# Tokens listed by one-hot products and gathered; the attention's output bias added on POOL

## The chip, the cores and the metric

The kernel runs on one core of a Trainium2 chip. The metric is the device time of one execution in microseconds (us), from the runtime's own measurement; several runs are given by their median. A profiled execution has a time of its own, and a span, from its first to its last instruction. The engines are PE (matrix products; PEld are its weight loads), DVE (vectors), ACT (activations), POOL (the general engine) and SP (which here only issues transfers).

## The reference, cut to what matters

6250 nodes of 256 numbers pass through a graph-attention layer over 100,000 edges, a dense two-layer network, and then a mixture of 8 experts of which each node takes 2. All numbers are float32.

```
xn  = layernorm(x)                      # then ln1 with gain and bias
out = edge_attention(...)               # softmax over the edges of each node
x1  = xn + alpha * (out @ Wo + bo)
x2  = x + x1 + beta * (gelu(ln2(x1) @ W1 + b1) @ W2 + b2)
xf  = layernorm(x2)
two = top_k(xf @ Wg + bg, 2)
y   = x2 + sum over e in two of (gelu(xf @ E1[e] + eb1[e]) @ E2[e] + eb2[e])
```

Each token is computed only by its own two experts here, so the routing stage must lay the tokens out expert by expert before the expert stage.

## The kernel before, in words

The nodes lie in 50 windows of 128 (49 hold tokens). The stages follow one another, each in a block of its own; a block ends with a barrier that every engine reaches after draining its queue. Inside a block each engine has its own program and waits on semaphores. The order of work is written out by hand; there is no planner.

`softmax_phase` (L721) works on DVE, mostly in long scans. Beside it POOL makes rows of zeros (L754) with the number of an unused output row in a 257th column (L757), and SP copies them over the whole table of slots, `slots_d`, in two transfers of 7,196 KB (L765).

`gather_phase` (L871) sums the weighted values of the edges into the windows: 248 units of four steps, in laps of four units. For each unit POOL works out each edge's place in its window (L933) and copies the exponents (L937); ACT makes three of the four 128x128 one-hot matrices by two activations (L913, L918); DVE makes the fourth (`pick`, L953), multiplies the values by the exponents (`weigh`, L946) and adds the sum of an earlier unit to its window (`add`, L961); PE does four products (L994). Rings are four deep. DVE's order within a unit is pick, weigh (of the next unit), add; at the beginning of a lap it also reads four window numbers into registers.

`attention_out_phase` (L999) goes through 25 pairs of windows. DVE divides by the softmax's sum (`divide`, L1068), PE turns the result (L1128), ACT copies it (L1102), PE multiplies it by Wo on top of a product of a row of ones with bo (L1139, L1141), ACT norms x (`h0`, L1112, two buffers), and DVE does alpha times the product plus h0 (L1079) and the statistics (L1083). POOL does nothing.

`ffn_phase` (L1157) is not touched.

`route_phase` (L1298) first works out the gates in 25 pairs of windows: ACT norms a pair into one of two buffers (`norm_pair`, L1389), PE turns it (L1509), DVE copies it (L1430), PE multiplies by Wg (L1519), DVE takes the 8 columns (L1434). Meanwhile SP loads the experts' weights and copies `acc`, the residual, to `out` (L1343 to L1351, in the order of its queue). Then DVE picks each token's two experts, PE counts the tokens of each expert (L1535), and DVE works out for each of the 98 columns (49 windows, two choices) the slot of each token (`place`, up to L1492). Then, window by window, ACT norms the window a second time with the token's number in column 257 (`norm_row`, L1401), and POOL sends its rows to the two slots of each token by two indirect transfers (`send`, L1370), in a ring of four.

`expert_phase` (L1539) goes through 56 pairs of tiles of 128 slots. SP loads a pair of the slots' table (L1569, ring of four); PE turns it (L1656); DVE copies it and the pair's first weights (`feed`, L1606, L1607); PE does the first products (L1666), ACT the gelu (L1638), PE the second products (L1677), DVE adds the bias (`take`, L1613), POOL adds the result to `out` by two indirect transfers that accumulate, at the token numbers in column 257 (`add`, L1588). An add waits until its own rows have landed, and only then may SP load into the buffer of that pair again:

```
pool.wait_ge(res_ready, n + 3)
...
pool.wait_ge(added, n * 32 + 32)
pool.sem_inc(left, 1)
```

## Time and profile before

| | us |
|---|---|
| median of three runs (lowest, highest) | 3107.79 (3104.19, 3113.05) |
| the profiled execution | 3098.65 |
| its span | 3096.4 |
| softmax stage, from and to | 1266 to 1383.5 |
| gather stage's products | 1399.8 to 1937.3 |
| attention output, first sum to last | 1955 to 2046.5 |
| dense network | 2051 to 2418 |
| routing: gates | 2418 to 2483.6 |
| routing: places, then sends | 2483.6 to 2648.2 |
| experts | 2648.2 to 3080 |

Busy over the whole span: PE 77%, DVE 57%, POOL 43%, ACT 36%. These shares are means over stages with different limits, so they say little here; each stage is read by itself. In a timeline a row is a run of like instructions of one engine: its start in us from the span's start, its length, the engine (with a q: its sequencer), the line, the operation, what it writes and reads, how many, and in brackets the idle time before it with what ended that. A product in float32 counts as two records on PE. A clock of 1.00 is 2.4 GHz, 0.50 is 1.2 GHz.

### The profile page before, as it was taken

Reading aid. Unit: us, or ns where it says so; the run is one execution under the profiler, and the core shown is the slowest. Engines: PE = TensorE matmul, PEld = TensorE weight load, DVE = VectorE, ACT = ScalarE, POOL = GpSimd, SP = SyncE. Lnnn points to the kernel's source line nnn. Section 1 sums busy time; section 2 is a strip of 40 time slices with the busy share of each in tenths; the row PEclk is TensorE's granted clock in tenths of the full one; section 3 lists DMA queues with packets and bytes.
Section 4 is the critical chain, followed back from the end, with each engine's and each line's share of the span. In section 5 each row is a group of like instructions: output and inputs, shape, how many; then the busy total and the mean of one; then the engine's idle time right before and its main releaser. Section 6 shows DMA issues by size and latency. Waiting matters only on the chain. (4 is left out here: it accounts for less than half of the span.)

```text
span 3096.4 us, 47642 instructions
## 1 busy us (share of the span) xinstructions
PE 2389.5 (77%) x9803; PEld 1824.4 (59%) x9804; DVE 1756.4 (57%) x2491; ACT 1116.6 (36%) x2450; POOL 1330.3 (43%) x1579
## 2 busy tenths in 40 slices
PE   2997777777777778318888888899999810799997
PEld 1655555554555555216666666568888810688886
DVE  6657667766667767888888888443333330122221
ACT  0223232323223323007777776333333412233332
POOL 2017777777777777104444444000000047244444
PEclk9998778788877777659999999999999655899999
DMA  5239999999999999926777877310000612244443
GB/s 135 95 120 345 341 342 343 338 341 342 340 342 343 339 341 343 255 59 205 243 243 242 242 242 235 92 36 17 17 20 17 212 58 104 55 69 68 71 69 54
DMA packets 479178, 597.13 MB, mean 193 GB/s; under 512 B 51539, under 2 KB 413094, under 8 KB 479032
## 3 DMA queue, kind: packets, MB, share of 16 engines
q0 software_dynamic: 87952, 247.12, 26.5%
q1 hardware_dynamic: 281249, 240.73, 26.3%
q10 hardware_dynamic: 109959, 109.07, 10.1%
q8 instruction: 8, 0.13, 0.0%
q14 instruction: 10, 0.08, 0.0%
HBM read 425.10 MB, written 171.66 MB: 193 GB/s over the span
## 5 line engine op out<-in xcount | busy, mean ns | idle before, releaser
L559 POOL DMA_INDIRECT x_or_keys<-kv_table,k_stage x832 | 787.2, 946 | 254.9 <-issue 228.2
L695 PE MATMUL q_ps<-r,onehotT 128*128 x1664 | 573.5, 506 | 98.7 <-ACT onehotT L627 98.3
L994 PE MATMUL sum_ps<-v_rows,onehot_v 128*128 128x264 f32 x1984 | 473.0, 392 | 81.8 <-issue 64.3
L695 PEld LDWEIGHTS q_ps<-r,onehotT 128*128 128x128 f32 x1664 | 400.6, 252 | 183.1 <-issue 114.8
L994 PEld LDWEIGHTS sum_ps<-v_rows,onehot_v 128*128 128x128 f32 x1984 | 363.4, 191 | 191.2 <-issue 112.8
L578 DVE TENSOR_TENSOR x_or_keys<-x_or_keys,ep_ps 128x1024 f32<-128x1024 f32 x208 | 253.5, 1219 | 250.3 <-DMA x_or_keys<-kv_table,k_stage 246.6
L1588 POOL DMA_INDIRECT out<-res_m,x_m x112 | 189.7, 1694 | 262.6 <-DVE res_m L1613 237.7
L946 DVE TENSOR_TENSOR v_rows<-v_rows 128x1024 f32<-128x1024 f32 x248 | 301.8, 1217 | 0.0
L633 ACT COPY k_stage<-src 128x4 int32 x204 | 39.4, 193 | 703.4 <-DVE x_or_keys L578 696.5
L585 DVE TENSOR_TENSOR x_or_keys<-x_or_keys,q_ps 128x1024 f32<-128x1024 f32 x208 | 252.6, 1215 | 67.7 <-PE q_ps L695 65.8
L913 ACT ACTIVATE far_v<-iota_row,place_v 128x128 bf16<-128x128 f32 x744 | 243.5, 390 | 107.7 <-POOL place_v L933 77.2
L679 PE MATMUL ep_ps<-we,ef 128*128 128x64 f32 x832 | 156.6, 318 | 148.7 <-DVE x_or_keys L578 132.2
L679 PEld LDWEIGHTS ep_ps<-we,ef 128*128 128x128 f32 x832 | 128.1, 221 | 212.1 <-issue 193.6
L590 DVE TENSOR_REDUCE scores<-x_or_keys 128x1024 f32 (+1 forms) x208 | 252.1, 1212 | 0.0
L1606 DVE COPY xT_m<-tp_m 128x512 f32<-128x512 f32 x56 | 38.7, 692 | 318.6 <-PE tp_m L1656 318.6
L933 POOL TENSOR_TENSOR place_v<-rel,first_key 128x4 f32 x248 | 165.0, 665 | 119.8 <-DVE onehot_v L953 57.3
L1357 POOL IOTA iota_p_r<- 128x1 f32 x1 | 0.1, 136 | 489.1 <-POOLq L1162 489.1
L1677 PE MATMUL y_ps_m<-expert_w,hT_m 128*128 x896 | 205.4, 383 | 3.7 <-issue 0.9
L1666 PE MATMUL h_ps_m<-xT_m,w_now 128*128 128x256 f32 x896 | 205.2, 383 | 2.9 <-DVE w_now L1607 2.9
L1666 PEld LDWEIGHTS h_ps_m<-xT_m,w_now 128*128 128x128 f32 x896 | 172.3, 193 | 26.8 <-DVE w_now L1607 1.8
L1677 PEld LDWEIGHTS y_ps_m<-expert_w,hT_m 128*128 128x128 f32 x896 | 166.3, 190 | 30.0 <-issue 9.7
L1275 PE MATMUL h_ps<-xT_f,w_f 128*128 128x256 f32 x800 | 178.9, 383 | 1.2 <-DVE xT_f L1210 1.2
(259 smaller groups left out, 3142.9 us busy)
## 6 DMA issues: line engine op xcount, KB each, us to landing
v_rows<-v_by_step SPq DMA_DIRECT2D x248, 512.0 KB, 4.3
v_by_step<-x_or_keys ACTq DMA_DIRECT2D x208, 512.0 KB
ef<-in_ef_t SPq DMA_DIRECT2D x832, 32.0 KB
slots_table<-zeros SPq DMA_DIRECT2D x2, 7196.0 KB, 45.6
x_m<-slots_table SPq DMA_DIRECT2D x56, 257.0 KB, 2.7
x_or_keys<-kv_table,k_stage POOLq DMA_INDIRECT x832
kv_table<-x_or_keys SPq DMA_DIRECT2D x50, 256.0 KB, 2.0
expert_w<-in_E SPq DMA_DIRECT2D x2, 4096.0 KB, 19.8
```

The costliest lines, as they stand in the source:

```text
L559: nc.gpsimd.indirect_dma_start(out=k[:, p, s, :], out_offset=None, in_=a.kv_d, in_offset=bass.IndirectOffsetOnAxis(ap=stage[:, p, s:s + 1] ...
L578: nc.vector.tensor_tensor(rows, rows, bcast(ep, [P, UNIT, HEADS, DH]), ALU.add).then_inc(ep_used, 1)
L585: nc.vector.tensor_tensor(rows, rows, q_ps[slot % 2][:].rearrange("p (s c) -> p s c", s=UNIT), ALU.mult).then_inc(q_used, 1)
L590: nc.vector.tensor_reduce(out=g.scores[:, bass.ds(n * UNIT, UNIT), :], in_=k[:, slot % BODY, :, 0:D].rearrange("p s (h d) -> p s h d", d=D ...
L679: last = nc.tensor.matmul(ep_ps[slot % 2][:, s * 2 * DH:(s + 1) * 2 * DH], ef[:, slot % BODY, s, :], we[:], start=True, stop=True)
L695: last = nc.tensor.matmul(q_ps[p % 2][:, s * D:(s + 1) * D], onehotT[:, p % 2, s, :], g.q[:, bass.ds(win, 1), :].rearrange("p o d -> p (o ...
L913: nc.scalar.activation(far[:, r % 2, s, :], g.iota_row[:], ACT.Abs, bias=place[:, r, s:s + 1], scale=-1.0).then_inc(far_ready, 1)
L946: nc.vector.tensor_tensor(rows, rows, bcast(v[:, r % RING, :, D:ACC][:, :, :, None], [P, UNIT, HEADS, DH]), ALU.mult).then_inc(weighted, 1)
L994: last = nc.tensor.matmul(sum_ps[r][:, 0:ACC], onehot[:, r, s, :], v[:, r, s, :], start=(s == 0), stop=(s == UNIT - 1))
L1588: nc.gpsimd.indirect_dma_start(out=a.out, out_offset=bass.IndirectOffsetOnAxis(ap=x[:, r, s, D:D + 1].bitcast(i32), axis=0), in_=res[:, r ...
L1666: last = nc.tensor.matmul(h_ps[f][:, 0:2 * P], w1[:, u, c * EH + f * P:c * EH + (f + 1) * P], xT[:, u, c, :], start=(c == 0), stop=(c == K ...
L1677: last = nc.tensor.matmul(y_ps[u][:, s * D:(s + 1) * D], hT[:, u, f, s * P:(s + 1) * P], g.w2[:, bass.ds(expert, 1), f, :].rearrange("p o ...
```

## The change

Softmax: the clearing of the slots' table goes, with its POOL and SP programs. Gather: ACT makes all four one-hot matrices of a unit; `pick` goes from DVE, and POOL no longer waits for it. Attention output: bo is copied to all partitions and multiplied by alpha once on DVE; POOL adds it to h0, and DVE's sum waits for POOL; PE's products of ones and bo go. Routing: SP stores the normed x of the gates, now in four buffers, to a table `xn_d`; the second norm and the sends go; DVE makes, for the tile (of 112) and the lane (of 128) of each token's slot, one-hot matrices in seven sets of 14, and PE sums their 98 products into a 128x112 table of token numbers; slots that are left empty get rows of zeros and of the unused outputs. Experts: POOL gathers the tiles from `xn_d` by these numbers, three pairs ahead, and adds by the same numbers; an add now waits for the landing of the pair before, not its own. The diff, cut to its core:

```diff
 def softmax_phase(nc, g, a):
...
-            nc.gpsimd.memset(zeros[:, :, 0:D], 0.0).then_inc(zeroed, 1)
-            for s in range(2):
-                nc.gpsimd.iota(zeros[:, s, D:D + 1].bitcast(i32), [[0, 1]], base=(TOKEN_WINDOWS + s) * P, channel_multiplier=1).then_inc(zeroed, 1)
...
-                sp.dma_start(a.slots_d.rearrange("(n s p) d -> p n s d", s=2, p=P)[:, :, s, :], bcast(zeros[:, s:s + 1, :], [P, PAIRS, D + 1])).then_inc(slots_cleared, 16)
-            sp.wait_ge(slots_cleared, 32)
 def gather_phase(nc, g, a):
...
-                    for s in range(BY_ACT):
+                    for s in range(UNIT):
                         nc.scalar.activation(far[:, r % 2, s, :], g.iota_row[:], ACT.Abs, bias=place[:, r, s:s + 1], scale=-1.0).then_inc(far_ready, 1)
                     act.wait_ge(summed, j + 1)
-                    act.wait_ge(far_ready, (j + 1 + RING) * BY_ACT)
-                    nc.scalar.activation(onehot[:, r, 0:BY_ACT, :], far[:, r % 2, :, :], ACT.Relu, ...
+                    act.wait_ge(far_ready, (j + 1 + RING) * UNIT)
+                    nc.scalar.activation(onehot[:, r, :, :], far[:, r % 2, :, :], ACT.Relu, ...
...
-                    pool.wait_ge(picked, j + 1)
...
-            def pick(j, r):
-                dve.wait_ge(placed, j + 1)
-                dve.wait_ge(summed, j + 1)
-                nc.vector.tensor_scalar(onehot[:, r % RING, BY_ACT, :], g.iota_row[:], place[:, r % RING, BY_ACT:UNIT], None, ALU.is_equal).then_inc(picked, 1)
...
-                    pe.wait_ge(picked, j + 1 + RING)
 def attention_out_phase(nc, g, a):
...
-            sp.dma_start(bo[:, 0, :], a.bo).then_inc(w_in, 16)
+            sp.dma_start(bo[:, 0, :], bcast(a.bo, [P, D])).then_inc(w_in, 16)
...
+            def add_bias(n, u, i, more):
+                pool.wait_ge(h0_ready, n + 3)
+                nc.gpsimd.tensor_tensor(h0[:, u, :, :], h0[:, u, :, :], bcast(bo[:], [P, 2, D]), ALU.add).then_inc(with_bo, 1)
...
-                dve.wait_ge(h0_ready, n + 3)
+                dve.wait_ge(with_bo, n + 1)
...
+            nc.vector.tensor_scalar(bo[:], bo[:], alpha[:], None, ALU.mult).then_inc(bo_ready, 1)
...
-                    nc.tensor.matmul(ps[u][:, s * D:(s + 1) * D], g.ones[:], bo[:, 0, :], start=True, stop=False)
 def route_phase(nc, g, a):
...
             sp.dma_start(a.out.rearrange("(w p) d -> p w d", p=P), g.acc[:, 0:OUT_WINDOWS, 0:D]).then_inc(y_out, 16)
+            sp.wait_ge(consts, 4)
+            sp.dma_start(xn_w[:, WINDOWS, :], zeros[:]).then_inc(zeros_out, 16)
+            def store(n, r):
+                sp.wait_ge(xn_ready, n + 1)
+                sp.dma_start(xn_w[:, bass.ds(n * 2, 2), :], xn[:, r, :, :]).then_inc(xn_out[r], 16)
+            with sp.Fori(0, WINDOWS // 8) as i:
+                for r in range(XR):
+                    store(i * XR + r, r)
+            store(WINDOWS // 2 - 1, 0)
...
-                    nc.gpsimd.indirect_dma_start(out=a.slots_d, out_offset=bass.IndirectOffsetOnAxis(ap=stage[:, r, k:k + 1], axis=0), in_=rows[:, r, :], in_offset=None).then_inc(sent[r], 16)
...
                 act.wait_ge(turned, n + 1)
+                act.wait_ge(xn_out[r], trip * 16 + 16)
...
-            def norm_row(w, r):
...
+            link(nc.vector.tensor_copy(tile_i[:], place[:]))
+            link(nc.vector.tensor_scalar(tile_i[:], tile_i[:], 7, None, ALU.arith_shift_right))
+            link(nc.vector.tensor_copy(tile_f[:], tile_i[:]))
+            link(nc.vector.scalar_tensor_tensor(lane_f[:], tile_f[:], -float(P), place[:], ALU.mult, ALU.add))
+            for n in range(SETS):
+                if n >= 2:
+                    dve.wait_ge(tokens_sum, n - 1)
+                cols = slice(n * SET, (n + 1) * SET)
+                nc.vector.tensor_tensor(in_tile[:, n % 2, :, :], bcast(g.iota_row[:, None, 0:TILES], [P, SET, TILES]),
+                                        bcast(tile_f[:, cols][:, :, None], [P, SET, TILES]), ALU.is_equal).then_inc(hot_tile, 1)
+                for k in range(SET):
+                    col = slice(n * SET + k, n * SET + k + 1)
+                    nc.vector.tensor_scalar(in_lane[:, n % 2, k, :], g.iota_row[:], lane_f[:, col], token[:, col],
+                                            ALU.is_equal, ALU.mult).then_inc(hot_lane, 1)
...
+            dve.wait_ge(tokens_sum, SETS)
...
+            for n in range(SETS):
+                pe.wait_ge(hot_tile, n + 1)
+                for k in range(SET):
+                    pe.wait_ge(hot_lane, n * SET + k + 1)
+                    last = nc.tensor.matmul(token_ps[:, 0:TILES], in_lane[:, n % 2, k, :], in_tile[:, n % 2, k, :], start=(n + k == 0), ...
+                last.then_inc(tokens_sum, 1)
 def expert_phase(nc, g, a):
...
-                sp.dma_start(x[:, r:r + 1, :, :], slots[:, bass.ds(n, 1), :, :]).then_inc(x_in[r], 16)
...
+            def gather(n):
+                r = n % RING
+                if n >= RING:
+                    pool.wait_ge(turned, n - RING + 1)
+                for s in range(2):
+                    nc.gpsimd.indirect_dma_start(out=x[:, r, s, :], out_offset=None, in_=a.xn_d,
+                        in_offset=bass.IndirectOffsetOnAxis(ap=g.token_of[:, tile:tile + 1], axis=0)).then_inc(x_in[r], 16)
+            def add(n):
+                if n >= 1:
+                    pool.wait_ge(added, n * 32)
+                    pool.sem_inc(left, 1)
+                pool.wait_ge(res_ready, n + 3)
+                for s in range(2):
+                    nc.gpsimd.indirect_dma_start(out=a.out, out_offset=bass.IndirectOffsetOnAxis(ap=g.token_of[:, tile:tile + 1], axis=0), in_=res[:, n % 2, s, :], in_offset=None, compute_op=ALU.add).then_inc(added, 16)
+            for n in range(RING - 1):
+                gather(n)
+            for n in range(PAIRS):
+                if n + RING - 1 <= LAST:
+                    gather(n + RING - 1)
+                add(n)
...
-                dve.wait_ge(left, n + RING - 1)
+                dve.wait_ge(left, n + 1)
```

## Rows read from the trace of the kernel before

**Rows 1.** Busy by stage: window, us, PE, PEld, DVE, ACT, POOL, clock, DMA, GB/s

```profile
2418.00:2483.60 65.60, 61.98 (x300) 61.49 (x300) 21.67 (x50) 27.07 (x50) 0.95 (x3) 0.50 0.77 246
```

**Rows 2.** Timeline, gather stage: start, length, engine, line, names, count, idle before

```profile
1712.64 0.43 DVE L961 TENSOR_TENSOR r<-r,sum_ps 128x264 f32 x1 [0.48 <-PE sum_ps L994]
...
1713.57 0.29 DVE L953 TENSOR_SCALAR onehot_v<-iota_row,place_v 128x128 f32<-128x128 f32 x1 [0.50 <-issue]
...
1713.77 1.22 DVE L946 TENSOR_TENSOR v_rows<-v_rows 128x1024 f32<-128x1024 f32 x1
1713.95 0.99 ACT L913 ACTIVATE far_v<-iota_row,place_v 128x128 bf16<-128x128 f32 x3
...
1715.09 3.80 PE L994 MATMUL sum_ps<-v_rows,onehot_v 128*128 128x264 f32 x16 [0.81 <-issue]
...
1715.49 0.97 ACT L913 ACTIVATE far_v<-iota_row,place_v 128x128 bf16<-128x128 f32 x3
...
1719.12 3.80 PE L994 MATMUL sum_ps<-v_rows,onehot_v 128*128 128x264 f32 x16 [0.23 <-issue]
```

**Rows 3.** Timeline, attention output: one pair of windows on PE and DVE

```profile
1959.66 0.69 PE L1139 MATMUL ps_o<-bo,ones 1*128 1x256 f32 x2
...
1960.29 1.13 PE L1141 MATMUL ps_o<-wo,attnT 128*128 128x256 f32 x4
...
1963.36 0.75 DVE L1079 SCALAR_TENSOR_TENSOR r<-ps_o,alpha,h 128x512 f32 x1 [1.34 <-PE ps_o L1141]
...
1963.47 0.69 PE L1139 MATMUL ps_o<-bo,ones 1*128 1x256 f32 x2
```

**Rows 4.** Timeline, POOL: a memset; the place beside DVE's product and clear of it

```profile
1266.44 0.53 POOL L754 MEMSET zeros<- 128x512 f32 x1 [10.13 <-POOLq L484]
...
1709.33 1.11 POOL L933 TENSOR_TENSOR place_v<-rel,first_key 128x4 f32 x1 [0.47 <-DVE onehot_v L953]
...
1715.13 0.20 POOL L933 TENSOR_TENSOR place_v<-rel,first_key 128x4 f32 x1
```

**Rows 5.** Source L765, the clearing of the slots: its two transfers' landing times

```profile
DMA to landing us min/median/max: 31.1/45.6/60.0
```

**Rows 6.** Timeline, routing: ACT's fifth pair, SP's copy of acc to out

```profile
2426.45 1.09 ACT L1389 ACTIVATE xn_r<-r,mv 128x256 f32 x2 [1.61 <-PE tp_r L1509]
...
2445.74 0.43 SPq L1351 DMA_DIRECT2D out<-r  x1
```

**Rows 7.** DMA issues, routing: count, KB each, us from issue to landing

```profile
out<-r SPq DMA_DIRECT2D x1, 6528.0 KB, 23.1
```

**Rows 8.** Timeline, routing: the last gates and the end of DVE's chain

```profile
2483.43 0.17 DVE L1434 COPY gs<-gate_ps 128x16 f32<-128x16 f32 x1 [1.40 <-PE gate_ps L1519]
...
2506.36 0.97 DVE L1490 TENSOR_TENSOR ran<-ran,hot 128x784 f32<-128x784 f32 x1
...
2508.95 0.21 DVE L1492 CAST place<-place_f 128x98 int32<-128x98 f32 x1
```

**Rows 9.** Timeline, the last send and the expert stage's first transposes

```profile
2633.66 0.96 POOL L1370 DMA_INDIRECT slots_table<-rows_r,stage_r  x1 [0.30 <-issue]
...
2648.19 1.12 PE L1656 MATMUL tp_m<-ident,x_m 128*128 128x128 f32 x4 [149.56 <-DMA x_m<-slots_table]
```

**Rows 10.** Source L1306, end of routing: POOL's drain, ns min/median/max, start

```profile
L1306 POOLq DRAIN  x1: 8063/8063/8063, 2636.5 to 2636.5; - x1
```

**Rows 11.** Page, part 5: costliest groups, POOL's gathers and adds (busy, mean ns)

```profile
L559 POOL DMA_INDIRECT x_or_keys<-kv_table,k_stage x832 | 787.2, 946 | 254.9 <-issue 228.2
...
L1588 POOL DMA_INDIRECT out<-res_m,x_m x112 | 189.7, 1694 | 262.6 <-DVE res_m L1613 237.7
```

**Rows 12.** Timeline, expert stage: the down products of three successive pairs

```profile
2761.53 3.32 PEld L1677 LDWEIGHTS y_ps_m<-expert_w,hT_m 128*128 128x128 f32 x16
...
2769.20 3.32 PEld L1677 LDWEIGHTS y_ps_m<-expert_w,hT_m 128*128 128x128 f32 x16 [0.30 <-issue]
...
2776.55 3.32 PEld L1677 LDWEIGHTS y_ps_m<-expert_w,hT_m 128*128 128x128 f32 x16
```

More of the change, by code:

```diff
@@ L967, in lap @@
                     if not (last_lap and r == RING - 1):
-                        pick(j + 1, r + 1)
                         weigh(i, j + 1, r + 1)
@@ L974, in _ @@
             dve.wait_ge(cleared, 2)
-            pick(0, 0)
             weigh(0, 0, 0)
@@ L1304, in route_phase @@
     HALF_E = EXPERTS // 2
-    RING = 4
     with ExitStack() as ctx:
@@ L1359, in _, with norm_pair @@
             nc.gpsimd.memset(ones[:], 1.0).then_inc(consts, 1)
[L1360 to L1380 removed]
+            nc.gpsimd.iota(token[:].rearrange("p (w k) -> p w k", k=2), [[P, W], [0, 2]], base=1, channel_multiplier=1,
+                           allow_small_or_imprecise_dtypes=True).then_inc(consts, 1)
+            nc.gpsimd.memset(zeros[:], 0.0).then_inc(consts, 1)
+            nc.gpsimd.iota(spare_row[:].rearrange("p (n s) -> p n s", s=2), [[0, TILES // 2], [P, 2]], base=W * P + 1,
+                           channel_multiplier=1, allow_small_or_imprecise_dtypes=True).then_inc(consts, 1)
         @block.scalar
         def _(act):
[L1384 removed]
+            def norm_pair(n, r, trip):
                 act.wait_ge(turned, n + 1)
+                act.wait_ge(xn_out[r], trip * 16 + 16)
                 for s in range(2):
                     w = n * 2 + s
[L1389 removed]
+                    last = nc.scalar.activation(xn[:, r, s:s + 1, :], g.acc[:, bass.ds(w, 1), 0:D], ACT.Identity,
                                                 bias=g.mv2[:, 1, bass.ds(w, 1)], scale=g.mv2[:, 0, bass.ds(w, 1)])
@@ L1393, in _ @@
             act.sem_inc(turned, 2)
-            with act.Fori(0, WINDOWS // 4) as i:
-                for u in range(2):
-                    norm_pair(i * 2 + u, u)
-            norm_pair(WINDOWS // 2 - 1, 0)
-            act.wait_ge(placed, 1)
-            def norm_row(w, r):
-                nc.scalar.activation(rows[:, r:r + 1, 0:D], g.acc[:, bass.ds(w, 1), 0:D], ACT.Identity,
-                                     bias=g.mv2[:, 1, bass.ds(w, 1)], scale=g.mv2[:, 0, bass.ds(w, 1)])
-                nc.scalar.copy(rows[:, r, D:D + 1].bitcast(i32), tokens[:, bass.ds(w, 1)])
-                nc.scalar.copy(stage[:, r, :], g.place[:, bass.ds(w * 2, 2)]).then_inc(row_ready, 1)
-            for r in range(RING):
-                norm_row(r, r)
-            with act.Fori(0, W // RING - 1) as i:
-                for r in range(RING):
-                    act.wait_ge(sent[r], i * 32 + 32)
-                    norm_row(i * RING + r + RING, r)
-            for w in range(W // RING * RING, W):
-                act.wait_ge(sent[w % RING], w // RING * 32)
-                norm_row(w, w % RING)
+            for r in range(XR):
+                act.sem_inc(xn_out[r], 16)
+            with act.Fori(0, WINDOWS // 8) as i:
+                for r in range(XR):
+                    norm_pair(i * XR + r, r, i)
+            norm_pair(WINDOWS // 2 - 1, 0, WINDOWS // 8)
         @block.vector
@@ L1499, in _, with turn @@
             link(nc.vector.tensor_copy(g.expert_row[:], of_pair[:]))
+            dve.wait_ge(tokens_sum, SETS)
+            sums = token_ps[:, 0:TILES]
+            link(nc.vector.scalar_tensor_tensor(spare_row[:], sums, 0.0, spare_row[:], ALU.is_equal, ALU.mult))
+            link(nc.vector.scalar_tensor_tensor(spare_row[:], sums, -1.0, spare_row[:], ALU.add, ALU.add))
+            link(nc.vector.tensor_copy(g.token_of[:], spare_row[:]))
         @block.tensor
         def _(pe):
-            def turn(n, u):
+            def turn(n, r):
                 pe.wait_ge(xn_ready, n + 1)
@@ L1525, in _ @@
             turn(0, 0)
-            with pe.Fori(0, WINDOWS // 4) as i:
-                for u in range(2):
-                    turn(i * 2 + u + 1, 1 - u)
-                    gates(i * 2 + u, u)
+            with pe.Fori(0, WINDOWS // 8) as i:
+                for r in range(XR):
+                    turn(i * XR + r + 1, (r + 1) % XR)
+                    gates(i * XR + r, r % 2)
             gates(WINDOWS // 2 - 1, 0)
@@ L1536, in _ @@
                                      start=True, stop=True).then_inc(counted, 1)
+            for n in range(SETS):
+                pe.wait_ge(hot_tile, n + 1)
+                for k in range(SET):
+                    pe.wait_ge(hot_lane, n * SET + k + 1)
+                    last = nc.tensor.matmul(token_ps[:, 0:TILES], in_lane[:, n % 2, k, :], in_tile[:, n % 2, k, :],
+                                            start=(n + k == 0), stop=(n == SETS - 1 and k == SET - 1))
+                last.then_inc(tokens_sum, 1)
 def expert_phase(nc, g, a):
```

125 lines of the change are left out of this document (47 added, 78 removed).

## The prediction

> **What bounds the kernel now.** I read the table of the stages first: one core, stages in sequence with a barrier between them, so each stage has its own bound and what a part of the change is worth is read inside its stage. The change touches five: softmax, gather, attention output, routing and experts. In the gates of the routing stage PE works at 1.2 GHz (clock 0.50) for the whole stretch although it is busy for 61.98 of 65.6 us, 300 records, 0.207 us each [rows 1]. I then read one lap (four units) of the gather stage in time order: PE runs two units in 3.80 us, stops 0.81, runs two more, stops 0.23: 8.64 us a lap [rows 2]. In the attention output PE is nearly without gaps, 3.81 us for a pair of windows, and DVE waits 1.34 in each [rows 3]. After the gates nothing works but POOL and ACT, who send 98 rows: from the cast of the places, which starts at 2508.95, to the experts' first transposes at 2648.19 are 139 us [rows 8, 9]. The experts are bound by PE, 7.67 and 7.35 us a pair by turns [rows 12].
>
> **The change, part by part.**
>
> *Softmax.* The clearing of the slots goes. Its transfers had landed 60 us after their issue at 1267 [rows 5], and the stage ran to 1383 on DVE's scans. Worth 0. It could gain only if a scan had waited for these bytes, and none reads them.
>
> *Gather (in the diff, not in its title).* DVE's fourth one-hot goes; ACT makes four instead of three. The chain behind each PE stop is: a unit ends, DVE adds its sums, picks, weighs, and PE may start the unit after next. The stop of 0.81: PE's two units end at 1714.28 (1715.09 less 0.81), so the first ended at 1712.38; add at 1712.64, registers read (0.50), pick at 1713.57, weigh at 1713.77, PE at 1715.09, 2.71 us, of which one unit (1.90) is PE's own work. The pick takes 0.20 of it, start to start [rows 2]. Without it that stop is 0.61 and the short one 0.03, the lap 8.24, saving 0.40 in each of 62 laps: 24.8 us. ACT is what could take this back. Its unit takes at least 1.54 (two runs of three, start to start) [rows 2]; four thirds of that is 2.05, or 8.2 a lap, which just fits, and the real cost is less since only some of it grows. ACT's results are made ahead of use (ring of four). The ends: 0 if ACT or POOL's place sets the pace, 64 if every PE stop went. I take 25.
>
> *Attention output.* Two bias products go from each pair on PE. Each holds 0.63 from its start to the next product's, so 3.81 falls to 2.55 [rows 3]. The other engines: DVE needs 3.81 less the 1.34 it waits, 2.47. POOL gets an instruction with two inputs of 128x512, which the trace does not show. Its low end is the memset of the same size, 0.53 [rows 4]; that moves one stream and this moves three, so the high end is 1.6; I take the middle, 1.1. It lies between ACT's norm and DVE's sum, with two buffers: hidden as long as it fits the pair. What threatens it: a POOL instruction that took 0.20 took 1.11 when DVE's product of two SBUF operands ran beside it, and ended with it [rows 4]. DVE's division in this stage is such an instruction. The Trainium skill's page "SBUF — State Buffer", section "Who interferes with whom", says that the two take turns, whichever starts first blocking the other fully; [rows 4] agrees for POOL as the loser, and the loser here may be DVE. The Trainium skill's page "GPSIMD Engine Reference", section "Elementwise — side-by-side cycle accounting", has POOL at 4497 ns for 2048 columns; an estimate from it is 1.1 us for 512. If the turns all fell on DVE, a pair would take 2.47 + 1.1 = 3.57; if POOL falls beside the sums and statistics (one SBUF operand) it takes nothing. I take 2.7, nearer to PE's 2.55 because POOL's norm becomes ready after DVE's sum, when DVE goes on to its statistics. DVE's sum now waits for POOL instead of ACT; behind it on DVE stand the statistics and the next division, and two pairs later ACT's norm, so a late POOL lengthens the pair only once it exceeds the two-buffer turn. Saving 1.1 for 23 pairs at full clock: 25 us; ends 6 and 29. The scaling of the bias by alpha (128x256) and its copy to all partitions cost some 0.3 at the start.
>
> *Routing, the gates.* ACT's normed pairs now have four buffers, each stored from SP's queue before it is used again. SP issues these stores only after its copy of acc to out, at 2445.74, which lands 23.1 us later, at 2468.8 [rows 6, 7]. Transfers of one queue land one after the other: the two clearings, issued 0.4 us apart, took 31.1 and 60.0 us [rows 5]. So store 0 lands at about 2469.9, and ACT's fifth pair, now at 2426.45 [rows 6], waits for it. **Cost 43.4 us**: PE's gates and DVE's copies are queued behind that pair, and the last gates move from 2483.43 to 2526.9 [rows 8]; the clock is already at its lower level. The other 20 pairs keep their pace: a store then lands within the 10 us of four pairs. The low end of this term is 0 (stores served beside the copy).
>
> *Routing, the list.* The places are ready at 2509.16 now, 2552.6 then [rows 8]. Added on DVE: four small casts, about 1 us; seven sets of one comparison over 1568 columns (twice the 0.97 of 784 columns [rows 8], 1.94) and 14 of 128 columns (0.20 each, the pick's spacing [rows 2]): 7 x 4.74 = 33.2; then 14 small ones at about the cast's 0.21, 3 us. PE adds 98 products of 112 columns, two records each: at the gates' 0.207 a record 40.6 us, half of that at the higher clock [rows 1]. The products are wider than the gates' 8 columns, so I expect the clock to rise and DVE to set the pace: 37 us in all, ends 37 and 45. Removed: the 98 sends, and the drain of POOL's queue behind them, 8.06 us [rows 10], since POOL issues no DMA here any more. Then a barrier of 0.5 and the first gather: two issues of 0.95 with 0.30 between, and a landing of at most 2.8 (the last send's issue at 2633.66 to the drain's start at 2636.5 [rows 9, 10]): 4.1. First transposes at 2552.6 + 37 + 0.5 + 4.1 = 2594, not 2648.19 [rows 9]: **54 us saved**, 43 fewer than without the stall.
>
> *Experts.* SP's loads become two gathers by POOL, 0.946 each [rows 11]; the adds stay (1.694 mean). With gaps of 0.3 POOL has 2 x 1.25 + 2 x 2.0 = 6.5 us a pair, under PE's 7.35. A load had to wait until the adds of four pairs earlier had landed; a gather waits only for the transposes. The alternating 7.67 against 7.35 [rows 12] is, as I read it, this late load; if it goes, up to 0.2 x 54 = 12 us. I take 8; ends 12 and minus 25 (POOL at 8 us a pair).
>
> **The sum.** 25 + 25 + 54 + 8 = 112. The profiled execution took 3098.65 us (span 3096.4), 9.1 under the median of the three runs, so 2986.7 against it and 2996 against the median.
>
> **Rivals.**
> *The stores slip past the copy.* The gates keep their time and the 43 us come on top: 2953. Against it: the two clearings landed in turn [rows 5]. Chance 0.13.
> *Turns and ACT.* DVE's division loses every turn to POOL in the attention output (3.57 a pair instead of 2.7, 20 us lost), and ACT, at 2.16 a unit, holds the gather lap where it is (25 lost): 2996 + 45 = 3041. For it: POOL's and DVE's turns [rows 4], and ACT's 2.05 against a unit of 2.06 [rows 2]. Chance 0.17. The first half is the rule of the Trainium skill's page "SBUF — State Buffer", section "Who interferes with whom"; the trace shows it for POOL waiting, not yet for DVE.
> *The experts turn to POOL's queue (slower than before).* An add may be issued only once that of the pair before has landed, and gathers now share its queue. If the second of a pair's two issues, some 2 us after the first, lands L later, a pair takes at least 2 + L. Today that wait fits into 7.35 [rows 12], so L is under 5.4. The three other parts gain 104 us; over 54 pairs that is 1.9 each, so the point is a pair of 7.5 + 1.9 = 9.4, L = 7.4. At L = 9 a pair is 11, 3.5 x 54 = 189 lost, and the time 3108 + 189 - 104 = 3193. Against it: the adds of today leave POOL idle for over half of each pair (262.6 us before 112 adds [rows 11]). Chance 0.06.
> *The change does not do what it says* would be a list that PE sets after all, at the lower clock, 8 us more: 3004, inside the forecast.
>
> **How the numbers follow.** The forecast, 2996, has 0.64 (its own range 2970 to 3022). The range of 2942 to 3045 takes in the first two rivals, 2953 and 3041, with a little for the unknown costs beyond them; it leaves out the slow case and the joint ends of several terms. A measurement of this kernel can tell 0.3% (9 us) from no change. Faster by more: the forecast and the first two rivals, 0.94, less 0.02 for losses that meet by chance near zero: 0.92. Within: 0.02. Slower: 0.06.
>
> **What would show it.** In the new profile: gather laps of about 8.2 us with PE's stops at 0.6 and near 0; ACT busy over 90% there; attention pairs of 2.6 to 2.8 and DVE's division no longer than now; ACT's fifth pair waiting some 43 us for a store, with its landing at 2470 on today's scale; the list in 37 us with DVE without gaps; no drain of 8 us; expert pairs near 7.4. It is wrong if the gates show no hole, if attention pairs stay above 3.3, or if POOL in the experts has no idle time.

## The result, and the profile after

The changed kernel took 2999.44 us (median of 4 runs, 2998.26 to 3002.87) against 3109.1 for the kernel before in the same series (4 runs, 3104.19 to 3113.05): a ratio of 0.965, 95% interval 0.9633 to 0.9667. Forecast were 2996 and a range of 2942 to 3045. That the time came within 3.4 us of the forecast is luck in part: the terms of the sum erred by up to 11 us, and the errors nearly cancel. Barriers stand between the stages, so each can be measured by itself, from the first transfer that SP issues in it (the experts from their first transposes) to that of the next:

| stage, us | before | after | difference | forecast |
|---|---|---|---|---|
| gather | 553.7 | 532.5 | -21.2 | -25 |
| attention output and dense network | 480.1 | 466.3 | -13.7 | -25 |
| routing | 229.9 | 178.1 | -51.8 | -54 |
| experts, to the end | 448.2 | 430.5 | -17.7 | -8 |
| sum | | | -104.5 | -112 |

The two profiled executions, 3098.65 and 2999.88, differ by 98.8: the stages ahead of the gather, 6.2 longer in the second, take some of the sum back (5.9 of it before the softmax, where nothing was changed; the softmax itself took 117.4 for 117.1, so the clearing was worth nothing). Untouched stages drift between executions (the attention output and the dense network took 506 us for 480 in the profile of e7 below, which is that of its longest run), which is why the stages are the better measure of the parts.

**Gather.** Timeline of one lap of the changed kernel.

```profile
1895.38 1.28 ACT L894 ACTIVATE far_v<-iota_row,place_v 128x128 bf16<-128x128 f32 x4 [0.48 <-POOL place_v L912]
...
1897.56 0.43 DVE L933 TENSOR_TENSOR r<-r,sum_ps 128x264 f32 x1 [0.48 <-PE sum_ps L963]
...
1898.53 1.23 DVE L925 TENSOR_TENSOR v_rows<-v_rows 128x1024 f32<-128x1024 f32 x1 [0.54 <-issue]
...
1899.86 7.63 PE L963 MATMUL sum_ps<-v_rows,onehot_v 128*128 128x264 f32 x32 [0.67 <-ACT onehot_v L899]
...
1908.14 7.63 PE L963 MATMUL sum_ps<-v_rows,onehot_v 128*128 128x264 f32 x32 [0.65 <-ACT onehot_v L899]
```

Four units now run without a stop where [rows 2] had two and two; one stop of 0.65 is left, and the lap is 8.28 us. The profile names ACT for that stop, but DVE's product ends just before it, and stood behind 0.54 of "issue", the reading of four registers. Which of the two it is, the experiments settle.

**Attention output.** Timeline of two pairs of windows.

```profile
1960.29 0.75 DVE L1058 SCALAR_TENSOR_TENSOR r<-ps_o,alpha,h 128x512 f32 x1 [1.56 <-POOL h L1029]
1961.13 1.27 POOL L1029 TENSOR_TENSOR h<-h,bo 128x512 f32<-128x512 f32 x1 [1.07 <-ACT h L1092]
1961.19 0.75 DVE L1062 BATCH_NORM_STATS2 st_o<-r  x2
...
1961.86 1.08 DVE L1047 TENSOR_TENSOR attn<-r,rs 128x512 f32 x1
...
1963.00 0.65 PE L1108 MATMUL tp_o<-ident,attn 128*128 128x128 f32 x4 [1.83 <-DVE attn L1047]
...
1963.69 0.59 ACT L1082 COPY attnT<-tp_o 128x512 f32<-128x512 f32 x1 [2.64 <-PE tp_o L1108]
...
1964.17 1.09 ACT L1092 ACTIVATE h<-xs_o,mv 128x256 f32<-128x256 f32 x2
...
1965.34 1.28 POOL L1029 TENSOR_TENSOR h<-h,bo 128x512 f32<-128x512 f32 x1 [2.95 <-ACT h L1092]
...
1966.85 0.75 DVE L1058 SCALAR_TENSOR_TENSOR r<-ps_o,alpha,h 128x512 f32 x1 [1.55 <-POOL h L1029]
```

PE, which was nearly without gaps [rows 3], now waits 1.83 in every second pair, and DVE waits 1.55 for POOL. Two pairs take 6.56 (1960.29 to 1966.85), 3.28 each, not 2.7. The chain is in the rows: sum, statistics, division, PE's turn, ACT's copy of it, ACT's norm, POOL's add, the next sum.

**Routing.** Timeline of the gates and the list.

```profile
2416.74 0.44 SPq L1338 DMA_DIRECT2D out<-r  x1
2417.22 18.13 SPq L1340 DMA_DIRECT2D xn_table<-zeros_r  x1
2435.73 24.64 SPq L1344 DMA_DIRECT2D xn_table<-xn_r  x13
2441.38 2.07 ACT L1375 ACTIVATE xn_r<-r,mv 128x256 f32 x4 [45.27 <-DMA xn_table<-xn_r]
...
2495.96 0.17 DVE L1404 COPY gs<-gate_ps 128x16 f32<-128x16 f32 x1 [1.40 <-PE gate_ps L1509]
...
2520.19 0.21 DVE L1463 CAST tile_i_r<-place_f 128x98 int32<-128x98 f32 x1
...
2521.23 1.79 DVE L1471 TENSOR_TENSOR in_tile<-iota_row,tile_f_r 128x1568 f32<-128x1568 f32 x1
2522.93 3.67 DVE L1475 TENSOR_SCALAR in_lane<-iota_row,lane_f_r,token_r 128x128 f32<-128x128 f32 x14
...
2526.53 1.78 DVE L1471 TENSOR_TENSOR in_tile<-iota_row,tile_f_r 128x1568 f32<-128x1568 f32 x1
...
2561.90 0.22 DVE L1489 CAST token_of<-spare_row 128x112 int32<-128x112 f32 x1
2563.45 1.02 POOL L1571 DMA_INDIRECT x_m<-xn_table,token_of  x1 [171.54 <-SPq L1542]
...
2567.59 1.12 PE L1654 MATMUL tp_m<-ident,x_m 128*128 128x128 f32 x4 [7.36 <-DMA x_m<-xn_table,token_of]
```

The hole is there: ACT's fifth pair waits 45.27 us for a store. The stage begins at 2389.49, so the pair starts 51.9 us into it; the forecast was 51.7 (2469.9 less 2418.25). A set of the list takes 5.30 (2521.23 to 2526.53), seven of them 37. No drain of 8 us [rows 10] stands ahead of the first gather.

**Experts.** Timeline, PE's loads of the down products of three pairs; then POOL's last drain, in the changed kernel and in the one before (the columns are count and shortest/median/longest in ns, and its start).

```profile
2750.64 3.32 PEld L1675 LDWEIGHTS y_ps_m<-expert_w,hT_m 128*128 128x128 f32 x16
2757.99 3.32 PEld L1675 LDWEIGHTS y_ps_m<-expert_w,hT_m 128*128 128x128 f32 x16
2765.33 3.32 PEld L1675 LDWEIGHTS y_ps_m<-expert_w,hT_m 128*128 128x128 f32 x16
```

```profile
L1542 POOLq DRAIN  x1: 2179/2179/2179, 2995.7 to 2995.7; - x1
```

```profile
L1544 POOLq DRAIN  x1: 6752/6752/6752, 3089.4 to 3089.4; - x1
```

But for one of 7.87 and the last two, every pair now takes 7.35, where [rows 12] has 7.67 and 7.35, and the last drain is 4.6 shorter, which nothing in the forecast covered.

### The profile page after: what moved, and what is told of

It is laid out like the page before. It is cut to its first block and busy times, and to the rows that moved or that the text cites. A ratio compares the mean times of both kernels' runs of the same rounds, so it can differ in the third digit from the quotient of the medians.

```text
span 2998.1 us, 46499 instructions
## 1 busy us (share of the span) xinstructions
PE 2366.3 (79%) x9899; PEld 1833.4 (61%) x9900; DVE 1753.8 (58%) x2355; ACT 1165.6 (39%) x2551; POOL 1360.0 (45%) x1617
## 5 line engine op out<-in xcount | busy, mean ns | idle before, releaser
L894 ACT ACTIVATE far_v<-iota_row,place_v 128x128 bf16<-128x128 f32 x992 | 314.0, 387 | 48.2 <-POOL place_v L912 27.8
L1585 POOL DMA_INDIRECT out<-res_m,token_of x112 | 187.0, 1670 | 96.8 <-DVE res_m L1611 74.1
L1571 POOL DMA_INDIRECT x_m<-xn_table,token_of x112 | 112.1, 1001 | 205.4 <-SPq L1542 171.5
L912 POOL TENSOR_TENSOR place_v<-rel,first_key 128x4 f32 x248 | 154.5, 623 | 111.6 <-ACT far_v L894 103.6
L899 ACT ACTIVATE onehot_v<-far_v,one_pv 128x512 f32<-128x512 bf16 x248 | 179.0, 722 | 8.0
## 6 DMA issues: line engine op xcount, KB each, us to landing
out<-r SPq DMA_DIRECT2D x1, 6528.0 KB, 23.3
```

The source lines that it names most:

```text
L894: nc.scalar.activation(far[:, r % 2, s, :], g.iota_row[:], ACT.Abs, bias=place[:, r, s:s + 1], scale=-1.0).then_inc(far_ready, 1)
L1585: nc.gpsimd.indirect_dma_start(out=a.out, out_offset=bass.IndirectOffsetOnAxis(ap=g.token_of[:, tile:tile + 1], axis=0), in_=res[:, n % 2, ...
```

## The experiments

The series shared runs of the kernel before, whose medians were 3102.5 to 3106.3. "After" is the changed kernel, 2999.44, from a series whose median of the kernel before was 3109.1. So a difference of a few us against it says little by itself; the stages say more.

### Routing: the order of a queue, or the transfer engines

**e1**, after with SP's stores first:

```diff
             sp.dma_start(bg[:], bcast(a.bg, [P, EXPERTS])).then_inc(w_in, 16)
-            sp.dma_start(g.w1[:].rearrange("p e (c n) -> p (e c) n", c=KC),
...
-            sp.dma_start(a.out.rearrange("(w p) d -> p w d", p=P), g.acc[:, 0:OUT_WINDOWS, 0:D]).then_inc(y_out, 16)
...
             store(WINDOWS // 2 - 1, 0)
+            sp.dma_start(g.w1[:].rearrange("p e (c n) -> p (e c) n", c=KC),
...
+            sp.dma_start(a.out.rearrange("(w p) d -> p w d", p=P), g.acc[:, 0:OUT_WINDOWS, 0:D]).then_inc(y_out, 16)
```

> The changed kernel with SP's queue in another order in the routing stage: the stores of the normed x come right behind the two small loads, and the experts' weights and the copy of acc to out come after the last store. My theory: store 0 lands late in the changed kernel (ACT's fifth pair waits 45 us) only because it stands in one queue behind 8 MB of weights, SP's 21 us of issuing the two expert biases and the copy. Then the hole in the gates goes: ACT's fifth pair starts within 4 us of the fourth, the routing stage falls from 178 to about 135 us, and the time from 2999 to 2956 (range 2953 to 2962). The copy, issued some 90 us after the stage's start, lands before the list is done at 130. Rival: the 16 DMA engines are what is short, so that the same bytes only move the wait: the stage then ends with SP's queue, at 160 us or more, and the time stays above 2980.

Measured: 2955.32 (2954.28 to 2958.39). The routing stage took 136.8 for 178.1. Its timeline, on ACT and SP:

```profile
2389.11 2.08 ACT L1375 ACTIVATE xn_r<-r,mv 128x256 f32 x4 [1.51 <-PE tp_r L1499]
...
2392.87 1.09 ACT L1375 ACTIVATE xn_r<-r,mv 128x256 f32 x2 [1.69 <-PE tp_r L1499]
...
2469.86 0.44 SPq L1349 DMA_DIRECT2D out<-r  x1
```

No norm waits for a store any more, and the copy, issued 85 us into the stage, ends unseen under the list.

**e2**, after with SP's order kept and the stores on ACT's queue:

```diff
-                sp.dma_start(xn_w[:, bass.ds(n * 2, 2), :], xn[:, r, :, :]).then_inc(xn_out[r], 16)
+                nc.scalar.dma_start(xn_w[:, bass.ds(n * 2, 2), :], xn[:, r, :, :]).then_inc(xn_out[r], 16)
```

> The changed kernel with SP's order kept (weights, biases, copy) but the stores of the normed x issued by ACT on its own queue, each right behind its norm. They now stand in no queue behind the copy, but share the 16 DMA engines with it and with the weights. If the order within the queue makes the hole, stores land within 10 us of their issue even beside the copy, the hole of 45 us shrinks to under 8, and the time is 2956 to 2965 (some us more than with the stores first on SP's queue, if at all, for 25 issues on ACT). If the shared engines make it, a store that runs beside the weights and the copy still lands 20 us or more after its issue, and the time is 2980 or more.

Measured: 2957.32 (2956.86 to 2959.3), the stage 138.7. From its DMA issues in that stage (KB each, median us to landing):

```profile
out<-r SPq DMA_DIRECT2D x1, 6528.0 KB, 30.9
xn_table<-xn_r ACTq DMA_DIRECT2D x25, 256.0 KB, 6.1
```

Sharing the transfer engines costs something: a store takes 6.1 to land for 2.1 in the changed kernel, the copy 30.9 for 23.3. But four buffers nearly cover 6.1, and the hole is gone: ACT waits for a store three times, 3.0 us in all. So the order within SP's queue made it, not the engines' rate.

The Trainium skill's page "DMA: Bandwidth & Descriptors", section "Issuing engines are not separate DMA queues", says that transfers of different issuing engines run on the same 16 DMA engines and interleave, and that a second issuer saves only the issuing time, usually small. The rows agree with the interleaving; the saving here was 42 us, since what stood first in the other queue no longer had to be waited for.

### Attention output: the loop, or the shared port

**e3**, after with ACT's norm ahead of its copy:

```diff
-                if more:
-                    take_turned(n + 1, 1 - u)
                 act.wait_ge(x_in[u], i * 16 + 16)
                 act.wait_ge(x1_ready, n + 1)
...
                 last.then_inc(h0_ready, 1)
+                if more:
+                    take_turned(n + 1, 1 - u)
```

> The changed kernel with two steps of ACT's program swapped in the attention output: the norm of x for pair n comes ahead of the copy of the turned pair n+1. My theory for the pair of 3.28 us (2.7 was forecast): the two-pair loop of 6.56 runs from DVE's sum over its statistics, its division, PE's turn, ACT's copy, ACT's norm and POOL's add to DVE's next sum, because the norm stands behind a copy that it does not need. With the norm first, norm and add run ahead of the loop: the pair falls to 2.55 to 2.8 us and the time by 12 to 18 us, to 2981 to 2987. Rival: the port that DVE and POOL share makes it (DVE's division takes 1.08 beside POOL's add where it takes 0.69 alone, every second pair). That is worth 0.4 in two pairs, so the pair then stays at 3.1 or more whatever ACT's order, and the time at 2994 or more.

Measured: 2982.68 (2980.9 to 2986.05), 16.8 less; the stage with the dense network 449.5 for 466.3. Its timeline:

```profile
1955.03 0.75 DVE L1058 SCALAR_TENSOR_TENSOR r<-ps_o,alpha,h 128x512 f32 x1 [0.45 <-PE ps_o L1120]
...
1956.78 0.69 DVE L1047 TENSOR_TENSOR attn<-r,rs 128x512 f32 x1
1957.17 1.43 POOL L1029 TENSOR_TENSOR h<-h,bo 128x512 f32<-128x512 f32 x1 [1.03 <-ACT h L1090]
...
1959.91 1.27 POOL L1029 TENSOR_TENSOR h<-h,bo 128x512 f32<-128x512 f32 x1 [1.31 <-ACT h L1090]
1960.07 0.75 DVE L1058 SCALAR_TENSOR_TENSOR r<-ps_o,alpha,h 128x512 f32 x1 [0.45 <-PE ps_o L1120]
```

Two pairs take 5.04 (1955.03 to 1960.07), 2.52 each, and DVE's sum waits for PE and not for POOL. The division keeps its 0.69.

**e4**, after without POOL's add (the result lacks alpha times bo):

```diff
-            pairs(pool, add_bias, 0)
...
-                dve.wait_ge(with_bo, n + 1)
+                dve.wait_ge(h0_ready, n + 3)
```

> The changed kernel without POOL's add in the attention output: alpha times bo is left out of the result, and DVE's sum waits for ACT's norm again. It bounds what the add costs. The two-pair loop loses POOL's 1.27 us, the wait behind it and the division's 0.4 extra: 4.8 us, less than PE's 5.1 for two pairs. So PE bounds the pair at 2.55, 18 us less in all: 2981. If that is also what the swapped order of ACT gives, the add costs nothing once it is off the loop; if the swapped order stays 10 us above it, the add costs in another way (the port, or DVE's order).

Measured: 2981.11 (2980.11 to 2985.3); two pairs 5.13, the stage with the dense network 449.7. Its timeline:

```profile
1954.65 0.75 DVE L1049 SCALAR_TENSOR_TENSOR r<-ps_o,alpha,h 128x512 f32 x1 [0.51 <-PE ps_o L1111]
...
1957.14 0.66 PE L1099 MATMUL tp_o<-ident,attn 128*128 128x128 f32 x4 [0.57 <-DVE attn L1038]
...
1959.78 0.75 DVE L1049 SCALAR_TENSOR_TENSOR r<-ps_o,alpha,h 128x512 f32 x1 [0.54 <-PE ps_o L1111]
```

The pair of 2.57 is what was expected, but PE does not bound it: in two pairs PE stands still for 0.57 waiting for DVE's division, and DVE for 0.54 waiting for PE. With the norm first the add costs nothing that can be measured; in the changed kernel it cost some 17 us, through ACT's order.

### Gather: what sets the lap

**e6**, after with the gather stage of before:

```diff
-                    for s in range(UNIT):
+                    for s in range(BY_ACT):
...
+            def pick(j, r):
```

> The changed kernel with the gather stage of the kernel before: DVE picks the fourth one-hot again, ACT makes three. By the stages of the two traces that part gained 21 us (532.5 against 553.7 for the stage), where 25 were forecast. Theory: the parts of the change don't touch each other, since a barrier stands between the stages; the lap goes back to 8.64 us and the time up by 21, to 3018 to 3023. Rival: part of the difference between the two stages was drift between executions (the stages ahead of the change differ by 6 us in the two traces), so that the undone part is worth under 15 or over 27.

Measured: 3017.25 (3016.63 to 3018.27), 17.8 more, 0.75 under the lower end of what was expected; the stage took 554.2 for 532.5, 21.7 more. The part is worth about what its stage showed.

**e5**, after with POOL's place one unit ahead of its copy:

```diff
-                    pool.wait_ge(far_ready, (j + 1) * UNIT)
-                    nc.gpsimd.tensor_tensor(place[:, r, :], g.rel[:, bass.ds(base, UNIT)],
...
+                    if not (last_lap and r == RING - 1):
+                        work_out(j + 1, r + 1)
...
                     pool.wait_ge(summed, j + 1)
```

> The changed kernel with two steps of POOL's program swapped in the gather stage: the place of unit j+1 is worked out ahead of the copy of the exponents of unit j, which waits for PE. In the changed kernel a lap takes 8.28 us for PE's 7.63; ACT makes four units in 4 x 1.92 = 7.68 and loses 0.5 to a place that POOL issues late and that is stretched from 0.2 to 1.0 beside DVE's product. Theory: the late place sets the lap. With the place ahead ACT never waits and the lap falls to 7.7 to 7.8 us, 30 to 36 us over 62 laps: 2963 to 2970. Rival: the loads of the values are the next limit, close by: a buffer is refilled only when its unit is done, lands 4.4 us later, and DVE's product (1.22) and PE's unit (1.9) follow, some 8.0 us for the ring of four. Then the lap stays at 8.0 or more and the gain is under 18 us: 2982 or more.

Measured: 3000.36 (2995.93 to 3000.68): nothing. My theory fell. Its timeline:

```profile
1896.89 1.22 DVE L936 TENSOR_TENSOR v_rows<-v_rows 128x1024 f32<-128x1024 f32 x1 [0.53 <-issue]
...
1898.22 7.63 PE L974 MATMUL sum_ps<-v_rows,onehot_v 128*128 128x264 f32 x32 [0.65 <-issue]
...
1900.36 0.72 ACT L899 ACTIVATE onehot_v<-far_v,one_pv 128x512 f32<-128x512 bf16 x1 [0.64 <-PE sum_ps L974]
```

ACT has slack now (it waits 0.64 for PE), and PE's stop of 0.65 is still there, behind the product that follows the register read. The loads, which I had named as the rival, are not what this stop shows either.

**e9**, after with the registers read later in the lap:

```diff
-                wins = values_of(nc, g.group_row, mybir.EngineType.DVE, i * RING, RING, TABLE_WINDOWS - 1)
                 for r in range(RING):
                     ...
                         weigh(i, j + 1, r + 1)
+                    if r == 0:
+                        wins = values_of(nc, g.group_row, mybir.EngineType.DVE, i * RING, RING, TABLE_WINDOWS - 1)
                     add(j, r, wins[r])
```

> The changed kernel with one step of DVE's program moved in the gather stage: the four window numbers of a lap are read into registers behind the first product of the lap instead of ahead of it. The place ahead gave nothing (3000.4), and the one stop of PE that is left in a lap, 0.65 us, follows a product that stood 0.53 behind this read. Theory: the read sets the lap; moved by itself it leaves ACT's wait for the late place as the next limit, 4 x 1.92 + 0.5 = 8.18 us a lap for 8.28, and the time at 2992 to 2996. If the late place was only a consequence of the same stop, the lap falls to 7.7 to 7.9 at once and the time to 2964 to 2977. Rival: the loads (4.4 us to landing, then product and unit, ring of four) hold the lap at 8.0 or more, 2982 or more.

Measured: 2986.09 (2985.02 to 2987.85), 13.4 less; the stage 520.9 for 532.5, so 0.19 less a lap: 8.1. More than the first case, less than the second: the read had set the lap, the late place had not, and another limit lies just below.

**e10**, both edits:

> The changed kernel with both: the registers read behind the first product of a lap and POOL's place one unit ahead. Theory of the register read: PE's stop of 0.65 goes, the lap falls to PE's and ACT's 7.63 to 7.85 us, 27 to 40 us in all: 2960 to 2972. Rival of the loads: the lap stays at 8.0 or more and the time at 2982 or more.

Measured: 2985.37 (2984.59 to 2985.93), the stage 522.3: no more than e9. These are the numbers of the rival, the loads. Its timeline:

```profile
1886.02 12.27 SPq L884 DMA_DIRECT2D v_rows<-v_by_step  x7
...
1890.46 1.23 DVE L936 TENSOR_TENSOR v_rows<-v_rows 128x1024 f32<-128x1024 f32 x1 [0.20 <-DMA v_rows<-v_by_step]
...
1891.78 13.51 PE L975 MATMUL sum_ps<-v_rows,onehot_v 128*128 128x264 f32 x55 [0.23 <-issue]
```

A load issued at 1886.02 is waited for until 1890.46, its median landing of 4.4 us, and PE stops for the product behind it. Between 1420 and 1880 us DVE waits for a load 66 times, 22.6 us in all.

**e12**, all orders of e11 (below) with eight buffers for the values instead of four:

```diff
-        v = t.sb("v_rows", [P, RING, UNIT, ACC])
+        v = t.sb("v_rows", [P, VR, UNIT, ACC])
...
-                    sp.wait_ge(summed, j + 1)
+                    sp.wait_ge(summed, i * VR + r + RING + 1)
+                    load(i * VR + r + VR, r)
```

> The kernel with all four orders (2928.6), with eight buffers instead of four for the values that SP loads in the gather stage. The lap stopped at some 8.05 us there and the place ahead gave nothing by itself; what is left of PE's waits follows a product that waited for a load, and a load waits for its buffer's unit: landing 4.4, product 1.2, unit 1.9 and some 0.4 between make 7.9 to 8.1 for a ring of four. Theory of the loads: with eight buffers the lap falls to PE's and ACT's 7.63 to 7.75 us, 18 to 26 us over 62 laps: 2903 to 2911. Rival: the 16 DMA engines' rate (busy 0.82 in the stage) is the limit and not the ring, so the lap stays within 0.1 of 8.05 and the time at 2922 or more.

Measured: 2908.13 (2904.6 to 2909.33), 20.5 less than e11; the gather stage 499.5. PE in its timeline, eight units a row:

```profile
1652.81 15.30 PE L982 MATMUL sum_ps<-v_rows,onehot_v 128*128 128x264 f32 x64 [0.19 <-issue]
1668.30 15.30 PE L982 MATMUL sum_ps<-v_rows,onehot_v 128*128 128x264 f32 x64 [0.19 <-issue]
```

Eight units in 15.49, 7.75 for four. The ring was the limit, not the rate: between 1420 and 1880 us the DMA engines are busy for 0.86, 0.83 in e10, and DVE, which waited for 66 loads there in e10, waits for none; PE stops for 0.19 in two laps. One thing is not separated: e12 also goes round its loops every eight units and not every four. If PE's 0.19 belongs to that turn and stood in every lap before, halving it is worth some 6 of the 20.5 us (0.19 / 2 in 62 laps).

### Experts: the late load, and the drain

**e7**, the kernel before with two edits in the expert stage:

```diff
-        x = t.sb("x_m", [P, RING, 2, D + 1])
+        x = t.sb("x_m", [P, XR, 2, D + 1])
...
-            with pool.Fori(0, PAIRS // RING) as i:
-                for r in range(RING):
-                    add(i * RING + r, r)
+            for n in range(PAIRS):
+                add(n, n % XR)
```

> The kernel before, with two edits in the expert stage alone: eight buffers instead of four for the pairs that SP loads, and POOL's adds written out pair by pair instead of in a loop. The changed kernel gained 17.7 us in this stage where 8 were forecast: 12.3 in the pairs, 4.6 behind POOL's last add (its drain took 2.2 us instead of 6.75), 0.8 at the start. Theory: the pairs gained because every second load came late (it waits for the landing of the adds of four pairs earlier), so eight buffers give the kernel before the pair of 7.35 us throughout, 12 us less. For the drain: if it depends on the adds being a loop, it falls to about 2.2 us and the stage gains 17 in all, the time 3088 to 3093 against 3105 to 3109. Rival for the pairs: the late load is not the cause, and the pairs keep alternating 7.67 and 7.35. Rival for the drain: it depends on how the adds wait for their own rows to land, and stays at 6.75, so that the gain is 12.

Measured: 3094.38 (median of 12 runs, 3088.56 to 3113.17) against 3102.52 (17 runs): a ratio of 0.9969, 0.9955 to 0.9983, some 5 to 14 us. The 12 us expected of the buffers alone lie within that, the 17 expected with the drain do not. The stage took 434.9 in its profile for 448.2. Its down products and its last drain:

```profile
2771.39 3.33 PEld L1675 LDWEIGHTS y_ps_m<-expert_w,hT_m 128*128 128x128 f32 x16
2778.74 3.33 PEld L1675 LDWEIGHTS y_ps_m<-expert_w,hT_m 128*128 128x128 f32 x16
2786.08 3.32 PEld L1675 LDWEIGHTS y_ps_m<-expert_w,hT_m 128*128 128x128 f32 x16
```

```profile
L1545 POOLq DRAIN  x1: 6744/6744/6744, 3104.4 to 3104.4; - x1
```

The late load is shown: with eight buffers every pair but the last two takes 7.35, and PE's waits for a load, in the kernel before and in e7 (us in all, times, longest), shrink to the one at the stage's start:

```profile
PEld tp_m L1656 <- DMA x_m<-slots_table: 152.7, 9, 150.7
PEld tp_m L1654 <- DMA x_m<-slots_table: 150.2, 1, 150.2
```

The eight that are gone make 2.5 us; behind them stood 26 stops of PE ahead of the down products, 9.7 us, which e7 does not have either. In the kernel before, the load that SP issues at 2765.72 needs 2.7 to land (the median), and PE turns that pair at 2768.55. No run has the buffers without the adds written out, but nothing in the traces points at the adds.

The drain does not depend on the loop: written out, it takes 6.74. What shortens it in the changed kernel stays open. The rival, how an add waits for its landing, was not tried by itself; against it, in both kernels all adds have landed before the drain starts.

### All together

**e8** is after with the edits of e1, e3 and e5, **e11** with those and the edit of e9; no other line differs.

> The three orders together in the changed kernel: stores first on SP's queue, ACT's norm ahead of its copy in the attention output, POOL's place one unit ahead in the gather stage. The first two gave 44 and 17 us (2955.3 and 2982.7 against 2999.4). If the parts add, since barriers lie between them, this kernel takes 2999.4 - 44 - 17 less what the place ahead gives by itself: 2902 to 2908 by the theory of the late place, 2920 or more by its rival. Not additive would be a result more than 5 us off the sum of the three single gains.

> All orders together in the changed kernel: stores first on SP's queue, norm first on ACT in the attention output, place ahead on POOL and registers read later on DVE in the gather stage. Three of them gave 2939.9, the sum of the single gains to a microsecond; with the register read it takes what e10 gains besides: 2900 to 2913 by the theory, 2922 or more by the rival of the loads.

Measured: e8 2939.94 (2938.2 to 2941.01), 59.5 less than after, where the single gains give 44.1 + 16.8 - 0.9 = 60.0: the parts add. e11 2928.58 (2926.99 to 2930.75), which is the rival's side, for the reason that e10 and e12 show. e12, at 2908.13, is 0.9342 of the kernel before (0.9292 to 0.9392) and beats both kernels.

## Why the prediction was right, and where it was not

**Gates: right, and by its mechanism.** The forecast priced a hole of 43.4 us from the landing times of transfers ahead in one queue [rows 5, 7]. ACT waited 45.27, the last gates ended 106.6 into the stage for 65.4 before, 41 later, and e1 and e2 gave 44 and 42 back by two different edits that only change who stands behind whom. The stores did not slip past the copy, so the first rival had no part.

**List: right part, undersized.** From the places to the end of the list the changed kernel takes 41.9 (2520.19 to 2562.12) for 37 forecast. The step that failed is the 0.20 for a comparison of 128 columns, taken from the pick's spacing: the list's comparison, which has a second operation in it, takes 0.26 (3.60 for 14, start to start). That the second operation is the reason was not tested. The comparison over 1568 columns was put too high (1.70 for 1.94), and a set is 5.30 and not 4.74. What came behind (1.3 of barrier for 0.5) adds little; the gather's 4.1 was 4.14. The stage's 51.8 for 54 hides the miss: the last gates were 2.2 earlier in the stage than forecast, and from there to the places it took 1.5 less. That the clock would rise and DVE set the pace held:

```profile
2523.00:2561.00 38.00, 30.38 (x196) 29.49 (x196) 37.69 (x115) 0.00 (x0) 0.00 (x0) 0.83 0.00 1
```

Over the list (busy PE, PEld, DVE, ACT, POOL, then the clock) DVE works 37.69 of 38 and the granted clock is 0.83 in the mean, 0.50 in the gates. It stays at 0.50 up to 2528 us, and no run shows why it rose then.

**Gather: right, with the stop where it was put.** 8.24 was forecast for the lap, 8.28 came; the stops were 0.61 and 0.03, and are 0.65 and none. The 0.50 of register reading was named there as part of the chain; the experiments show that it, and not ACT, held the lap. ACT's unit took some 1.92 (1897.32 to 1899.24 in the changed kernel), not 2.16, so that half of the second rival had no part.

**Attention output: wrong by 11 us.** The step that failed is "a late POOL lengthens the pair only once it exceeds the two-buffer turn", used as if the turn had room. It was not added up. It runs over ACT's copy, because ACT norms pair n only after it has copied the turned pair n+1: 6.56 for two pairs, with POOL's 1.27 and its hand-over in it. A pair of 3.28 is just under the 3.3 that the prediction named as a sign of being wrong. The 2.55 was taken as PE's pace; e4 comes near it (2.57) for another reason, with DVE and PE waiting for each other, and less its stop PE needs 4.56 for two pairs, 2.28 each. POOL's add was put at 1.1 and took 1.27, a smaller error.

The rival of the turns was half right in its mechanism and wrong in its price. The division beside POOL's add takes 1.08 instead of 0.69, but only in every second pair, and e3 takes the whole loss away without taking the add away. There the division is first, keeps its 0.69, and POOL's add takes 1.43 for 1.27. The Trainium skill's page "SBUF — State Buffer", section "Who interferes with whom", says that the order of issue decides which of the two waits; these two kernels agree, with either engine as the loser. The loser's extra time is less than the overlap in these rows (0.39 for 0.54, 0.16 for 0.30), so the full blocking of which the prediction speaks does not show.

**Experts: wrong by 10 us, the other way.** The late load was the right cause (e7), but its price came from one pair of rows. From the first result to the last, DVE's `take` spans 412.4 us before (2666.55 to 3078.98) and 400.1 after, 12.3 less, where 8 was taken and 12 given as the end (as 0.2 x 54, which is 10.8). The 7.67 of those rows is one of the shorter late pairs: 25 of them take 7.62 to 8.39, 7.83 in the mean. The shorter drain, 4.6, was not foreseen, and the start gave 0.8. POOL's gathers did not stretch a pair, so the slow rival had no part.

## What to carry to other kernels

List what is ahead of a transfer in its own queue, with the landing times, before giving it a consumer that waits: here that arithmetic was right to 2 us, and putting the small urgent stores first was worth 44. When an engine's step is put between two others, add up the whole loop through every engine's program order; idle time on each of them says nothing about room in the loop. And when a limit is removed, expect the next one within a few tenths: the gather's lap went 8.64, 8.28, 8.1, 7.75 as the pick, the register read and the ring of four went in turn, and the releaser that the profile named (ACT) was none of them.

## What the runs showed of the hardware that was not expected

- The queue does not only land in turn, it holds its issuer. SP's issue of 128 KB of zeros behind the copy took 18.13 us, where the same issue ahead of the copy took 0.36 (e1); so store 0 was issued only at 2435.73, and everything behind it on SP waited too. It then took 5.4 to land, for a median of 2.1. e1 and e2 take away both, the hold and the place in the queue, so no run prices them apart.
- POOL's drain at the end of the program was 2.18 us in the profiles of the changed kernel and all its variants, 6.75 and 6.74 in the kernel before and e7. Its cause is open.
- Four register reads in DVE's program cost 0.53 us a lap (moving them gave back 0.19), and sat on the path of a stage of 62 laps although DVE waits for PE in most of its units.
